# Expert weights split beside the attention, and gate products folded into value and output weights

**Trace summary.** The page is one execution under the profiler, slowest core; times in us unless marked ns, Lnnn a source line. Parts: engine busy times, 40 slices in busy tenths (PEclk is TensorE's granted clock), DMA queues, the critical chain, the costliest instruction groups (busy, mean ns, idle before and its releaser), DMA issues.

```text
span 1582.1 us, 33224 instructions
## 1 busy us (share of the span) xinstructions
PE 1412.1 (89%) x12723; PEld 658.4 (42%) x12723; DVE 1055.1 (67%) x2240; ACT 967.7 (61%) x1175; POOL 1033.6 (65%) x558
## 2 busy tenths in 40 slices
PE   3788799999999999999968899999999987469996
PEld 1233344444444444432544133333333323457775
DVE  6477576767677676751466778888888805756564
ACT  1344688888888888889333156666666673312322
POOL 3000488888877888889566368888888897723331
PEclk9899999999999999999979599999999999569999
DMA  6787302020202111102058101212110016611100
GB/s 133 180 183 184 93 8 61 8 61 8 61 10 59 34 34 35 34 21 81 7 163 259 48 9 29 48 22 44 30 33 15 16 48 122 198 50 56 44 25 6
DMA packets 72426, 101.35 MB, mean 64 GB/s; under 512 B 34124, under 2 KB 50189, under 8 KB 71568
## 3 DMA queue, kind: packets, MB, share of 16 engines
q1 hardware_dynamic: 49584, 58.84, 13.9%
q0 software_dynamic: 18304, 35.67, 10.2%
q10 hardware_dynamic: 4384, 4.72, 0.9%
HBM read 82.49 MB, written 28.76 MB: 70 GB/s over the span
## 4 chain that ended last, share of the span: by engine, by line
PE 74%; DVE 11%; POOL 6%; issue 3%; DMA 2%; ACT 2%; SPq 1%; DVEq 0%; POOLq 0%; ACTq 0%
PE ps L1256 19%; PE ps L1355 12%; PE ps L1153 12%; PE ps L1197 6%; POOL arena L761 4%; DVE amax L1786 4%; PE ps L1211 3%; PE ps L1549 2%; PE ps L1541 2%; PE ps L1439 2%; POOL arena L812 2%; PE ps L1543 2%; PE ps L1542 1%; DVE arena L1634 1%; PE ps L1551 1%
## 5 line engine op out<-in xcount | busy, mean ns | idle before, releaser
L761 POOL TENSOR_TENSOR arena<-arena 128x1024 f32<-128x1024 f32 x208 | 491.7, 2364 | 127.8 <-ACT arena L1001 101.2
L1256 PE MATMUL ps<-arena 128*64 128x512 f16 (+1 forms) x3072 | 387.9, 383 | 21.1 <-DVE amax L1680 15.6
L1680 DVE CUSTOM_DVE_ANT_0 arena<-ps,arena 128x512 bf16<-128x512 f32 x512 | 341.0, 691 | 86.7 <-PE ps L1256 84.8
L1786 DVE TENSOR_REDUCE amax<-ps 128x1 f32<-128x512 f32 x512 | 335.2, 689 | 76.2 <-PE ps L1153 74.1
L949 ACT ACTIVATE arena<-ps 128x1024 f32<-128x1024 f32 x256 | 261.3, 1024 | 169.6 <-PE ps L1153 164.2
L812 POOL TENSOR_TENSOR arena<-arena 128x1024 f32<-128x1024 f32 x128 | 302.0, 2376 | 96.0 <-ACT arena L949 90.7
L1153 PE MATMUL ps<-arena 96*32 96x512 f16 (+1 forms) x4096 | 297.6, 394 | 18.5 <-DVE amax L1786 7.4
L1256 PEld LDWEIGHTS ps<-arena 128*64 128x64 f16 (+1 forms) x3072 | 172.0, 109 | 311.5 <-issue 129.3
L1001 ACT ACTIVATE arena<-ps 128x1024 f32<-128x1024 f32 x256 | 261.0, 1020 | 64.0 <-PE ps L1256 57.8
L979 ACT ACTIVATE ps<-arena 128x1024 f32<-128x1024 uint8 x258 | 265.1, 1028 | 10.8 <-PE ps L1306 2.6
L1355 PE MATMUL ps<-arena 128*64 128x512 f32 x1024 | 265.1, 596 | 4.3 <-ACT arena L1001 4.1
(11 more groups left out here) (182 smaller groups left out, 1590.6 us busy)
## 6 DMA issues: line engine op xcount, KB each, us to landing
arena<-in_L_ffn_W POOLq DMA_DIRECT2D x32, 512.0 KB, 4.5
arena<-in_adj POOLq DMA_DIRECT2D x16, 512.0 KB, 8.3
arena<-gnn_q SPq DMA_DIRECT2D x21, 256.0 KB, 4.6
gnn_q<-arena SPq DMA_DIRECT2D x16, 256.0 KB, 4.9
gnn_k<-arena SPq DMA_DIRECT2D x16, 256.0 KB, 5.4
gnn_v<-arena ACTq DMA_DIRECT2D x16, 256.0 KB, 5.0
arena<-gnn_v SPq DMA_DIRECT2D x8, 512.0 KB, 6.0
arena<-in_L_ffn_W POOLq DMA_DIRECT2D x16, 256.0 KB, 5.7
```

The source lines that it names most:

```text
L761: pool.tensor_tensor(total, first, A.p[:, n % RING, :], ALU.add).then_inc(A.s.summed, 1)
L1256: m = pe.matmul(bank[c:c + A.dim, :], weights[:, c:c + A.dim], moving, start=start, stop=stop, skip_group_check=onto)
L1680: nc.vector.tensor_tensor_reduce(out=A.junk[:, u % 2, :], in0=bank, in1=mask_rows[:, qt, mb * BLOCK:(mb + 1) * BLOCK], scale=1.0, scalar=- ...
L1786: nc.vector.tensor_reduce(amax[:, u // NB, u % NB:u % NB + 1], ps[:, 6 + job % 2, :], AX.X, ALU.max)\
```

**Old kernel.**

| | before |
|---|---|
| median of 3 runs | 1578.13 us (1576.38 to 1579.61) |
| the profiled execution's own time | 1583.86 us |
| its span | 1582.1 us |
| busy: TensorE, VectorE, ScalarE, GpSimd | 1412.1, 1055.1, 967.7, 1033.6 us |
| L812, sum of a pair of probability tiles, GpSimd | 2376 ns each |
| L785, low part of a weight chunk, GpSimd | 2140 ns each |
| L825, normalised tile of the residual, GpSimd, 1150 to 1400 us | 1225 ns each |
| L949, exponential of a unit, ScalarE | 1024 ns each |
| L1063, a normed tile, ScalarE, 1150 to 1400 us | 587 ns each |
| the chain of waits, 841.60 us: DMA of the first queries | 8.07 us |
| timeline, 805.07 and 812.72 us: L1634, two tiles each | 3.02 and 3.56 us |
| last low part before the gathers, L785 | from 1387.61 us, 2.36 us |
| granted clock, 870 to 885 and 885 to 900 us | 0.50 |

**Computes.**

```python
x = x + gnn(layernorm(x), adj, ...)         # masked attention, 8 heads of 64, 2048 nodes, width 256
h0 = layernorm(x)
q, k, v = h0 @ Wq + bq, h0 @ Wk + bk, h0 @ Wv + bv      # 8 heads of 32
o = softmax(q k^T / sqrt(32)) v @ Wo + bo
h = layernorm(h0 + o) * ln1_g + ln1_b
probs = softmax(h @ gate_W + gate_b)        # 8 experts
idx, gw = argmax(probs), max(probs)
out = (gelu(h @ W1[idx] + b1[idx]) @ W2[idx] + b2[idx]) * gw
x = x + out
```

**Patch.** The 16 chunks of W1 are loaded by SyncE's queue during the second attention; ScalarE makes the high part (step 8c + 1), GpSimd the low part (step 8c + 5). The first normalisation of the residual's tiles moves from GpSimd to ScalarE. The gate weights, times the gain, are multiplied with the output weights and stand as eight more columns beside them, and as eight more columns of the value weights; raw logits then come with values and with the output projection. Normalisation, biases and means are put in afterwards from three constant rows. Turning of normed tiles and products with the gate weights are gone, and ScalarE normalises all tiles of the second residual.

```diff
-            W = 2 * EXPERTS
-            pool.wait_ge(G.s.proj_used, T)
-            load_weights(0, first_weights(0), FF)
-            for c in range(W):
-                if c + 1 < W:
-                    if c >= 1:
-                        pool.wait_ge(s_w_split, 2 * c)
-                    load_weights(c + 1, first_weights(c + 1), FF)
-                pool.wait_ge(s_w_in[c % 2], 16 * (c // 2 + 1))
-                pool.tensor_copy(chunk(w1h, c), w_in[:, c % 2, :]).then_inc(s_w_split, 1)
-                low_part(c, chunk(w1h, c), chunk(w1l, c), 2 * c + 1)
...
-                pool.tensor_scalar(xs[:, t, :], xs[:, t, :], mv[:, t, 0:1], rstd[:, t:t + 1], ALU.subtract, ALU.mult)\
-                    .then_inc(s_base, 1)
-                pool.wait_ge(s_base, 2 * t + 1)
+                pool.wait_ge(s_normed1, t + 1)
                 pool.tensor_tensor(xs[:, t, :], xs[:, t, :], bias_o, ALU.add).then_inc(s_base, 1)
...
+                if s % 8 == 5 and s // 8 < W:
+                    c = s // 8
+                    pool.wait_ge(s_w_hi, c + 1)
+                    low_part(c, chunk(w1h, c), chunk(w1l, c))
...
+                def first_high(c):
+
+                    act.wait_ge(s_w_in[c % 2], 16 * (c // 2 + 1))
+                    nc.scalar.activation(chunk(w1h, c), w_in[:, c % 2, :], ACT.Copy).then_inc(s_w_hi, 1)
+
+                def first_norm(t):
...
+                    nc.scalar.activation(xs[:, t, :], xs[:, t, :], ACT.Identity, bias=neg_mean[:, t:t + 1],
+                                         scale=rstd[:, t:t + 1]).then_inc(s_normed1, 1)
...
                     if (0, s) in tiles:
                         exp_unit(0, s)
+                    if s % 8 == 1 and s // 8 < W:
+                        first_high(s // 8)
+                    if s % 8 == 3 and s // 8 < T:
+                        first_norm(s // 8)
...
             for t in range(T):
                 act.wait_ge(F.s.v_full, t + 1)
-                nc.scalar.activation(F.v[:, t, :], ps[:, 4 + t % 2, 0:D], ACT.Copy).then_inc(F.s.v_out, 1)
+                nc.scalar.activation(F.v[:, t, :], ps[:, 4 + t % 2, 0:D], ACT.Copy)
+                nc.scalar.activation(raw[:, t, :], ps[:, 4 + t % 2, D:DE], ACT.Copy).then_inc(F.s.v_out, 1)
...
+                def constant_rows():
+
+                    pe.wait_ge(F.s.prep, 4 * KC + 4)
+                    for c in range(KC):
+                        pe.matmul(ps[:, 2, 0:D], bv_square[:, c, :], fwo_gate[:, c, 0:D], start=c == 0, stop=c == KC - 1)
+                    for c in range(KC):
+                        pe.matmul(ps[:, 2, D:DE], bv_square[:, c, :], fwo_gate[:, c, D:DE], start=c == 0, stop=False)
+                    for c in range(KC):
+                        pe.matmul(ps[:, 2, D:DE], bo_square[:, c, :], gate_gain[:, c, :], start=False, stop=c == KC - 1)
...
-            output_projection(F, fwo, HEADS * UNITS, 32 * HEADS, turned_beside)
+            output_projection(F, fwo_gate, HEADS * UNITS, 32 * HEADS)
...
-            for t in range(2):
-                logits(t)
-            for t in range(T - HALF - 4, T):
-                turn_hidden(t)
-                logits(t - 2)
-            logits(T - 2)
-            logits(T - 1)
...
             def residual(t):
-                dve.wait_ge(F.s.proj, t + 2)
+                if t == 0:
+                    dve.wait_ge(F.s.prep_dve, 5)
+                dve.wait_ge(F.s.proj, t + 1)
+                nc.vector.tensor_tensor(raw[:, t, :], ps[:, t % 4, D:DE], raw[:, t, :], ALU.add).then_inc(s_hsum, 1)
                 nc.vector.tensor_tensor(ts[:, t, :], ps[:, t % 4, 0:D], xs[:, t, :], ALU.add).then_inc(F.s.proj_used, 1)
...
-            for t in range(HALF, T):
-                nc.vector.tensor_scalar(ts[:, t, :], ts[:, t, :], mv2[:, t, 0:1], rstd[:, t:t + 1],
-                                        ALU.subtract, ALU.mult).then_inc(s_normed[1], 1)
-            dve.wait_ge(s_lg, T)
-            nc.vector.tensor_tensor(logits, ps[:, 5, 0:T * EXPERTS].rearrange("p (t e) -> p t e", t=T),
-                                    gate_b.unsqueeze(1).to_broadcast([P, T, EXPERTS]), ALU.add).then_inc(s_lg_out, 1)
...
+            nc.vector.tensor_tensor(logits, raw, of_tokens(rstd), ALU.mult).then_inc(s_lg_out, 1)
+            nc.vector.tensor_tensor(choice, of_tokens(neg_mean[:, :]), of_experts(2), ALU.mult).then_inc(s_lg_out, 1)
+            dve.wait_ge(s_lg_out, 2)
+            nc.vector.tensor_tensor(logits, logits, choice, ALU.add).then_inc(s_lg_out, 1)
+            dve.wait_ge(s_lg_out, 3)
+            nc.vector.tensor_tensor(logits, logits, of_experts(1), ALU.add).then_inc(s_lg_out, 1)
```

More of the change, by code:

```diff
@@ L137 @@
 A_PARTS = 4
+DE = D + EXPERTS
 ROWS = 6
@@ L175, in fused_graph_ffn @@
         gwo = at(16, [P, 4, D], F32)
-        bias_o = at(17, [P, D], F32)
-        bv_square = at(186, [P, KC, P], F32)
+        bias_o = at(16, [P, D], F32)
+        fwo_gate = at(17, [P, KC, DE], F32)
+        raw = at(19.5, [P, T, EXPERTS], F32)
+        bv_square, bo_square, lb_square = (at(156 + i, [P, KC, P], F32) for i in range(3))
+        wo_turned = at(159, [P, KC, KC, P], F32)
         fwq, fwk, fwv, fwo = (at(20 + 2 * i, [P, KC, D], F32) for i in range(4))
@@ L190, in fused_graph_ffn @@
         gws = [at(kb, [P, 2, KC, HEADS * 64], F16) for kb in (156, 160, 196)]
-        fws = [at(kb, [P, 2, KC, D], F16) for kb in (180, 182, 184)]
+        fws = [at(kb, [P, 2, KC, n], F16) for kb, n in ((180, D), (182, D), (184, DE))]
         v_st = at(184, [P, 2, BLOCK], F32)
@@ L332, in fused_graph_ffn @@
         bv_cols = sb("bv_cols", [P, 2], F32)
+        bo_cols = sb("bo_cols", [P, 2], F32)
+        gate_w = sb("gate_w", [P, KC, EXPERTS], F32)
+        gate_b = sb("gate_b", [P, EXPERTS], F32)
+        gate_gain = sb("gate_gain", [P, KC, EXPERTS], F32)
+        gate_const = at(19.125, [P, 3, EXPERTS], F32)
         G.sets, F.sets = 2, 2 * F.chunks
@@ L339, in fused_graph_ffn @@
         F.s.qk_stored += [sem(f"ffn_qk_stored{n}") for n in (2, 3)]
-        F.s.bias = sem("ffn_output_bias")
+        F.s.prep = sem("ffn_gate_parts_by_scalar")
+        F.s.prep_pe = sem("ffn_gate_parts_by_tensor")
+        F.s.prep_dve = sem("ffn_gate_parts_by_vector")
+        s_bo = sem("output_bias_in")
         b1_cols = sb("b1_cols", [P, EXPERTS * FC], F32)
@@ L354, in fused_graph_ffn @@
         slot_token = sb("slot_token", [P, SLOTS], I32)
-        gates = sb("gates", [P, SLOTS], F32)
+        gates = small[:, 96:96 + SLOTS]
         ln_cols = sb("ln_cols", [P, 2, KC], F32)
@@ L358, in fused_graph_ffn @@
         slot_expert = sb("slot_expert", [P, SLOTS], I32)
-        slot_expert_f = sb("slot_expert_f", [P, SLOTS], F32)
-        mv2 = sb("mv2", [P, T, 2], F32)
+        slot_expert_f = at(19.25, [P, SLOTS], F32)
+        mv2 = small[:, 64:96].rearrange("p (t a) -> p t a", a=2)
         stats = sb("stats", [P, T, 6], F32)
@@ L377, in fused_graph_ffn @@
         s_in_hi = sem("turned_input_high_out")
-        s_adj = [sem(f"adj_in{t}") for t in range(T)]
+        s_adj = [sem(f"adj_in{i}") for i in range(4)]
         s_adj_diag = sem("adj_diag")
@@ L390, in fused_graph_ffn @@
         s_w_in = [sem(f"expert_weights_in{i}") for i in range(2)]
+        s_w_hi = sem("expert_weights_high")
+        s_w_in_late = [sem(f"late_expert_weights_in{i}") for i in range(2)]
         s_w_split = sem("expert_weights_split")
@@ L440, in fused_graph_ffn, with chunk, weights_of @@
         FD_QK = 2 * 2 * NB
-        def turned_bank(t):
-            return ps[:, (4, 7)[t % 2], 0:D]
+        W = 2 * EXPERTS
+        def chunk(w, c):
+            return w[:, c * 1024:(c + 1) * 1024]
+        def weights_of(n):
+            c = n % W
+            if n < W:
+                src = fW["W1"][c // 2, (c % 2) * P:(c % 2 + 1) * P, :].unsqueeze(1)
+            else:
+                src = fW["W2"][c // 2, (c % 2) * 512:(c % 2 + 1) * 512, :].rearrange("(c p) d -> p c d", p=P)
+            return w_in[:, n % 2, :].rearrange("p (a b) -> p a b", b=FF if n < W else D), src
         def projected_beside(t):
@@ L502, in _ @@
             sp.dma_start(bk_cols[:, :], fW["bk"].rearrange("(c p) -> p c", p=P), allow_slow_non_contiguous=True).then_inc(s_fw, 16)
-            sp.dma_start(bv_cols[:, :], fW["bv"].rearrange("(c p) -> p c", p=P), allow_slow_non_contiguous=True).then_inc(s_fw, 16)
+            for dst, src in ((bv_cols[:, :], fW["bv"]), (bo_cols[:, :], fW["bo"]), (ln_cols[:, 0, :], fW["ln1_g"]),
+                             (ln_cols[:, 1, :], fW["ln1_b"])):
+                sp.dma_start(dst, src.rearrange("(c p) -> p c", p=P), allow_slow_non_contiguous=True).then_inc(s_fw, 16)
+            sp.dma_start(gate_w[:, :, :], fW["gate_W"].rearrange("(c p) e -> p c e", p=P)).then_inc(s_fw, 16)
+            sp.dma_start(gate_b[:, :], fW["gate_b"].partition_broadcast(P)).then_inc(s_fw, 16)
             def load_keys(A, h, p):
@@ L529, in load_gate_vectors @@
             def load_gate_vectors():
[L531 to L534, removed]
```

(166 more changed lines are left out.)

59 lines of the change are left out of this document (32 added, 27 removed).

**Predicted.** Bound in turn by VectorE's chains (before the second attention and before routing), TensorE within that attention and GpSimd in its last head; -8 - 3 + 2 - 8 + 2 + 2 = -13 us, hence 1564 us, range 1553 to 1573.

**Effect.** About level: a run takes 0.48% less time than it did.

The changed kernel takes 1570.24 us (median of 9 runs, 1566.78 to 1573.60) against 1578.13 us (median of 9 runs, 1573.93 to 1580.34). The ratio is 0.9952, with a 95% interval of 0.9941 to 0.9964: faster by about 8 us. 1564 us had been forecast.

A forecast was written before the change was run, and what follows sets the result against it.

The forecast's parts named there:

- VectorE let go ahead of the attention: Before the second attention: GpSimd's W1 splits no longer hold three pairs of VectorE's tiles, 3 x 2.7 = 8 us gained.
- Transfers relieved: Before the second attention: W1 loads leave a busy DMA stretch; of 8.07 us waiting for first queries, 3 us gained.
- constants: Before the second attention: the new constants cost TensorE some 2 us.
- More work for ScalarE and GpSimd inside the attention: Second attention: ScalarE gets 1.02 + 0.59 us more in eight steps, mostly hidden, 2 us lost.
- 26 us from delayed exponentials: Slower case, second attention: ScalarE's added work delays each step's second exponential, 16 x 1.6 us; about 1588 us, chance 0.06.
- The last heads: Last head of the attention, GpSimd setting the pace: two subtractions come, two normalisations of 1.2 us leave, 2 us lost.
- A shorter stretch at half clock: From 870 to 912 us: a shorter half-clock stretch may add a little gain, not sized.
- Logits: Before routing: turned tiles and gate products go, small additions come; some 8 us gained, GpSimd's W2 splits allowing at most 9.

The follow-up runs named there:

- a second comparison: The unaltered changed kernel timed once more beside the kernel before on the same chip: 1568.07 us (5 runs) against 1578.50, ratio 0.9927.

**Why the forecast had the right side and too large a gain.**

The kernel became faster for two reasons that each stand by themselves. With only the gate products folded into the value and output weights it takes 1572.8 us, and with only the W1 splits moved beside the attention 1572.4 us, against 1578.5 us before on the same chip (ScalarE makes the first normalisation of the residual's tiles in both). The larger saving of a stretch is the gate part's: from the last head's output to the first gather 71.0 and 71.5 us in two profiles of before became 60.7 and 60.4 us. What was overlooked is mainly the start of the second attention, where 3.4 us were lost on average and 1 us of gain had been counted. The forecast was 1564 us.

By the means of two profiles of each kernel (spans 1579.8 and 1567.0 us) the terms are:

- **VectorE let go ahead of the attention, forecast -8 us: measured -6.4 us.** The mechanism is right. Before, pairs of normalised tiles took 2.7 to 3.6 us while GpSimd was copying and subtracting; now all take 0.72 to 0.73 us. But the number of held pairs depends on how the two engines happen to meet: three in one profile of the kernel before, two in the other. The term was sized by the worse one. The Trainium skill states in SBUF — State Buffer, Who interferes with whom, that for VectorE's instructions in a mode with two ports the pair of ports shared with GpSimd is locked for a whole instruction, and the other engine is blocked, not slowed. The trace agrees: each held pair of before (3.02, 3.58 and 3.56 us) ends some 0.15 us after a subtraction of GpSimd ends.
- **Transfers relieved, -3 us, and constants, +2 us: measured +3.4 us.** This is the step that failed. Before, the chain waited 8.07 us for the first queries, and the DMA engines' busy share of 0.78 from 820 to 850 us was put down to the loads of W1; in the changed kernel, without nearly all of them, the share is 0.78 still. With the W1 loads out of the way (splits moved alone) the stretch from the last input tile to the first row maximum fell only from 31.2 to 30.3 us, 0.9 instead of 3: TensorE's projections and values were next in line, busy 37.8 of the 40 us from 811 us on in that kernel. As soon as TensorE sets this stretch, what is added to it counts in full: three kernels with the moved splits, the constants and the eight more columns take 32.6 us there in one profile each, 2.3 us more than with the splits alone. Whether the wait for the queries would have hidden such a loss before isn't shown. With the gate part alone and the W1 loads still in place the stretch took 32.0 us, 0.8 more than before, so there a part of the added products seems to have gone into the old wait.
- **More work for ScalarE and GpSimd inside the attention, +2 us: measured +0.5 us** (284.0 to 284.5 us over 11 groups of maxima). ScalarE's copies of W1 do hide. The way in which the time was to come out slower, 26 us from delayed exponentials, did not occur (its sum, 1578 + 26 - 17, gives 1587 us and not 1588).
- **The last heads, +2 us: measured +1.5 us** (134.5 to 136.0 us). With the gate part alone, where W1 is split ahead of the attention and GpSimd has no low parts there, they take 133.5 us in one profile, so the split of W1 costs about 2.5 us where GpSimd sets the pace. The two profiles of before differ by 1.6 us here.
- **A shorter stretch at half clock, "a little": measured -1.1 us** (58.65 to 57.55 us).
- **Logits, -8 us, no more than 9 allowed by GpSimd: measured -10.7 us.** The mechanism is right, somewhat undersized, and so was the bound: before, GpSimd's last low part ended at 1390.0 us and the gather began 9.8 us later. From the last head's output to the finished logits 37.6 and 36.1 us became 25.1 us in both profiles. 1 us of it is given back at the end, since the gather now waits for GpSimd's last low part of W2 (the list is ready at 1380.2, the low part at 1382.3 us). That end lies where it did, 61.1 us after the last head's output before and 60.6 us now, so faster logits can bring no more. Two of the four new logit operations took 2.21 and 2.85 us, where one held for 2 us had been counted.

The terms give -12.8 us in the profiles, where -13 were forecast, but the medians moved by 7.9 us, in a second comparison by 10.4 us. That the sums agree is luck in part: 4.4 us too many at the start of the attention and 1.6 in the pairs are made up by 2.7 us in the logits and 3.1 in three smaller terms. Against the median of 1570.2 us the forecast of 1564 us came out 6 us low. The profiled executions of before were longer than the medians (1583.9 and 1579.2 us, with medians of 1578.1 and 1577.7), those of the changed kernel lay one below and one above (1566.8 and 1571.2 us, with 1570.2 and 1568.1). So terms read from them come out 3 to 4 us too large in sum. What differs between an execution that is profiled and the median one, stretch by stretch, can't be seen from four profiles and stays open; so does whether the two parts, 5.7 and 6.1 us alone, hinder each other: their sum of 11.8 us counts ScalarE's first normalisation twice, and the intervals hardly tell it from the whole change's 7.9 and 10.4.

Why the gate part did not bring more is shown. After the change GpSimd's 16 subtractions for W2 hold VectorE's small operations, and together with the loads that take turns with them (4.2 to 8.9 us each in the chain of waits, a subtraction 2.1 to 2.3) they bound the first gather. Which of the two weighs more in that bound isn't parted by a run. With W2 itself copied by DMA in place of their results, VectorE's 53 operations took 14.1 us in place of 36.8 for 57, the stretch to the gather fell from 60.6 to 43.9 us, and the kernel took 1551.0 us. The Trainium skill has in the same section that a VectorE instruction with two inputs in SBUF contends with a GpSimd instruction that reads SBUF. The trace agrees: additions and products of two tiles that take 0.17 to 0.29 us elsewhere took 2.1 to 2.9 us beside subtractions of 2.1 us. Two operations with one input, of 0.17 and 0.18 us elsewhere, took 1.96 and 2.54 us.

**What to carry to other kernels.**

A wait for a transfer is worth only the distance to the next engine in line: before counting its relief, add up what TensorE has to do in the same stretch, and count added products in full once it leads. Small operations of VectorE beside long ones of GpSimd on SBUF can cost the remainder of the long one, as here; look for rows of the same shape with two very different durations, and count them in more than one execution, since their number varies. Compare stretches of at least two profiles of each kernel when the difference sought is below 1%, as one pair here showed 17 us where the medians moved by 8.

**What had not been expected of the hardware.**

The experts' stage became 21 us shorter, 161.4 instead of 182.4 us, when TensorE's third product of each group read the same weights as the first two instead of their low parts in another place; shapes, types and number of products were the same. Windows of the kernel that reads one place:

```profile
1427.00:1467.00 40.00, 38.81 (x494) 34.87 (x492) 28.64 (x62) 13.93 (x52) 18.13 (x14) 1.00 0.15 46
```

and of the changed kernel, at the same place of the stage:

```profile
1442.00:1482.00 40.00, 38.40 (x421) 31.09 (x420) 24.50 (x52) 10.88 (x40) 15.80 (x12) 1.00 0.15 44
```

At full clock and with TensorE busy in both, 494 products go into 40 us instead of 421. When the second place held a copy of the weights, so that the values were the same and only the place another, the stage took 183.6 us: it isn't the values. The addresses are formed from a register with the expert's number, one for each place; whether forming them costs the time, or something else about the second place, wasn't tried and stays open. The rows of these 40 us show where the time lies. The third product of a W2 group, the one that was changed, starts 0.11 us after the second in both kernels. The first product of the group starts 0.14 us after the W1 product ahead of it in the changed kernel and 0.07 us in the other, and the first of a W1 group 0.11 and 0.09 us, on average.
